# Chosen experts computed in expert 0's block, with a transposed first product: one core, float32

## The chip, the cores and the metric

One core of a Trainium2 chip. The metric is the device time of one execution in microseconds (us); less is better. All arithmetic is float32.

## The reference, cut to what matters

The program is a small model of 16 images with 548 tokens of 192 features each: patch embedding, two attention layers, a gated layer, and at the end a layer of nine experts. The change touches that last layer (and the place where its input is written out):

```python
D_MODEL, D_FF, N_EXPERTS = 192, 768, 9
xt = x.reshape(-1, d)                                   # 16*548 = 8768 tokens
route_prob = jax.nn.softmax(xt @ Ws + bs, axis=-1)
p, routes = jnp.max(route_prob, axis=-1), jnp.argmax(route_prob, axis=-1)
h = jax.nn.gelu(jnp.einsum('td,edf->tef', xt, W1) + b1, approximate=False)
out = jnp.einsum('tef,efd->ted', h, W2) + b2
common = out[:, 0, :]                                   # expert 0, for every token
sel = jnp.take_along_axis(out, routes[:, None, None], axis=1)[:, 0, :]
final = jnp.where((routes == 0)[:, None], common * scaling, pe * sel + (1.0 - pe) * common)
```

The kernel computes p times the chosen expert plus (1 - p) times expert 0 for every token, and adds the residual.

## The kernel before, in words

The layer is the function `experts` (L2121). It runs in four stages.

1. **`talking_heads`**, the attention layer before it, writes as it goes what the experts need. In its SP part, each image's normalised tokens go to the DRAM tensor `ex_tokens` with two DMAs (L1801, L1802), and their transpose to `ex_turned` with one (L1804). Its end waits until all of these have landed.
2. **Expert 0's block** (L2188 to L2419). For each image b, TensorE makes the first product with the weights `wz` as stationary operand, in pairs on the two halves of 64 partitions (L2389); ScalarE takes gelu, with the bias per partition (L2226); TensorE makes the second product (L2404); VectorE adds it, weighted, to the residual X (L2300); SP stores X to `ex_result` (L2209, L2210). VectorE counts on the side which token goes to which expert, and GpSimd scatters token numbers and weights into lists sorted by expert (L2267), which TensorE turns at the end of the block (L2418, L2419). ScalarE's queue loads the other experts' weights.
3. **`chosen_experts`** (L2442), a block of its own after a barrier. The sorted list is cut into 77 tiles of 128 slots (`NS = SLOT_TILES`), each of one expert. Per tile j: GpSimd gathers 128 token rows of `ex_tokens` by an indirect DMA (L2469, `fetch`); TensorE turns them (L2495); ScalarE copies them to `ce_xT` (L2543); first product with the tokens stationary, 384 columns per matmul (L2505); gelu over 128x768 in one instruction (L2547); TensorE turns the gelu output (L2514); VectorE copies it (L2558); second product (L2523); VectorE adds the bias (L2563) and multiplies by the token's weight (L2565); GpSimd adds the rows to `ex_result` by an indirect DMA (L2481).
4. A block of 16 DMAs that copies `ex_result` to the output (L2432, L2438).

Every engine executes its own list in order. A wait holds everything behind it on its engine. On GpSimd the loop over tiles is, with `fetch(j + 2)` at the head of turn j and the scatter of tile j at its end:

```python
for j in range(NS):
    if j + 2 < NS: fetch(j + 2)
    pool.wait_ge(scaled, j + 1)
    if j: pool.wait_ge(sent, 16 * j)
    pool.indirect_dma_start(result, ..., y[:, j % 2, :], None, compute_op=ALU.add)
```

On TensorE, turn j is `turn_tokens(j + 1)`, `turn_gelu(j)`, `first_product(j + 1)`, `second_product(j)` (L2529 to L2535).

## Time and profile before

| | us |
|---|---|
| median of 3 runs | 5069.28 (5063.53 to 5074.62) |
| the profiled execution, its own time | 5068.83 |
| its span | 5067.1 |
| expert 0's block, first to last matmul | 4268.1 to 4569.1 |
| chosen experts, first gather to last scatter | 4574.9 to 5034.8 |
| copy to the output | 5042.1 to 5067.1 |

### The profile page before, as it was taken

How to read it: one execution, taken by the hardware profiler on the slowest of the kernel's cores; microseconds unless marked ns; L12 is line 12 of the kernel's file. 1: busy time of each engine (PE TensorE's matmuls, PEld its weight loads, DVE VectorE, ACT ScalarE, POOL GpSimd, SP SyncE). 2: the span in 40 equal slices, each digit the busy share in tenths (PEclk: the TensorE clock that was granted, in tenths of full speed). 3: DMA queues.
4: the chain of work that ended last, by engine and by line, in shares of the span. 5: the costliest groups of instructions: out<-in, count | busy, mean ns of one | idle time of the engine just before them, and what ended most of it. 6: DMA issues, size and time to landing. Idle time of an engine off the chain costs nothing. (4 is left out here: it accounts for less than half of the span.)

```text
span 5067.1 us, 135444 instructions
## 1 busy us (share of the span) xinstructions
PE 4792.1 (95%) x55600; PEld 3890.5 (77%) x55600; DVE 2444.7 (48%) x7290; ACT 2087.0 (41%) x4626; POOL 1598.0 (32%) x2443
## 2 busy tenths in 40 slices
PE   3999998999949999999999999999999998999997
PEld 2566775666638888888888888888888887886775
DVE  3665554566635555554555455545554554322222
ACT  0443442455524544444444444444544443221221
POOL 0000001566633333333333333323333331323443
PEclk7999997899979999999999999999999999999998
DMA  3112110000000000000000000000000001631223
GB/s 86 25 25 48 35 35 6 1 1 1 1 17 2 9 2 9 9 9 2 9 9 6 6 9 9 6 5 9 9 2 9 9 9 37 113 56 31 35 35 78
DMA packets 79538, 103.10 MB, mean 20 GB/s; under 512 B 14667, under 2 KB 68246, under 8 KB 78679
## 3 DMA queue, kind: packets, MB, share of 16 engines
q1 hardware_dynamic: 42636, 57.46, 4.7%
q0 software_dynamic: 17392, 15.32, 2.1%
q10 hardware_dynamic: 18907, 21.66, 2.0%
q8 instruction: 454, 7.44, 0.6%
q14 instruction: 149, 1.22, 0.1%
HBM read 59.15 MB, written 41.53 MB: 20 GB/s over the span
## 5 line engine op out<-in xcount | busy, mean ns | idle before, releaser
L2096 PE MATMUL PS<-th_kT,th_qg 64*125 64x274 f32 x10560 | 1416.6, 400 | 0.0
L1823 POOL TENSOR_TENSOR th_qg<-th_qT,th_th 128x180 f32<-128x180 f32 x1760 | 846.0, 502 | 1683.6 <-PE PS L2096 1669.7
L2004 ACT ACTIVATE th_P<-PS 110x600 f32<-110x600 f32 x880 | 647.6, 736 | 1231.0 <-PE PS L2083 1231.0
L1930 DVE TENSOR_REDUCE th_nmx<-PS 125x1 f32<-125x548 f32 x880 | 641.4, 729 | 880.0 <-PE PS L2096 880.0
L2083 PEld LDWEIGHTS PS<-th_mixn,th_P 61*110 61x110 f32 x17600 | 980.4, 173 | 102.7 <-issue 24.6
L2096 PEld LDWEIGHTS PS<-th_kT,th_qg 64*125 64x125 f32 x10560 | 938.2, 184 | 142.3 <-POOL th_qg L1823 0.2
L2083 PE MATMUL PS<-th_mixn,th_P 61*110 61x60 f32 x17600 | 976.2, 254 | 2.6 <-ACT th_P L2004 1.8
L2014 ACT ACTIVATE th_P<-PS,th_nb 125x548 f32<-125x548 f32 x880 | 621.5, 706 | 106.6 <-DVE th_nb L1933 106.6
L1220 POOL TENSOR_SCALAR ga_P<-ga_P,ga_rw 110x110 f32<-110x110 f32 (+4 forms) x240 | 265.1, 1116 | 205.1 <-DVE ga_rw L1380 205.1
L2115 PE MATMUL PS<-th_P,th_v 110*32 110x90 f32 (+1 forms) x11520 | 261.9, 251 | 1.3 <-ACT th_P L2004 0.8
L2115 PEld LDWEIGHTS PS<-th_P,th_v 110*32 110x32 f32 x11520 | 241.2, 114 | 27.7 <-issue 26.7
L1933 DVE TENSOR_SCALAR th_nb<-th_nmx,th_b 125x1 f32<-125x1 f32 x880 | 240.0, 273 | 32.2
L1947 DVE TENSOR_SCALAR th_mixn<-th_mix,th_rs 125x60 f32<-125x60 f32 x880 | 225.0, 256 | 31.8
L2505 PE MATMUL PS<-ex_w,ce_xT 96*128 (+1 forms) x616 | 222.5, 504 | 1.4 <-ACT ce_xT L2543 0.6
L1440 ACT ACTIVATE ga_PT<-PS 110x440 f32<-110x440 f32 (+3 forms) x240 | 102.5, 427 | 245.0 <-PE PS L1521 243.1
L2481 POOL DMA_INDIRECT ex_result<-ce_y,ex_token_of x77 | 121.9, 1583 | 237.6 <-DVE ce_y L2565 237.6
L908 PE MATMUL PS<-pf_wK,pf_xT 64*110 64x456 f32 x960 | 195.1, 553 | 1.4 <-ACT pf_xT L799 1.4
L2014 ACT ACTIVATION_READ_ACCUMULATOR th_P<-PS,th_nb 125x1 f32 x880 | 178.1, 202 | 0.0
L2563 DVE TENSOR_TENSOR ce_y<-PS,ex_b 128x192 f32<-128x192 f32 x77 | 27.6, 358 | 300.4 <-PE PS L2523 296.5
L2505 PEld LDWEIGHTS PS<-ex_w,ce_xT 96*128 96x128 f32 (+1 forms) x616 | 112.2, 192 | 78.2 <-issue 14.9
L2523 PEld LDWEIGHTS PS<-ex_w,ce_hT 128*128 128x128 f32 x924 | 154.4, 190 | 21.7 <-issue 1.4
L2523 PE MATMUL PS<-ex_w,ce_hT 128*128 x924 | 163.0, 326 | 1.2 <-DVE ce_hT L2558 1.2
(324 smaller groups left out, 6409.6 us busy)
## 6 DMA issues: line engine op xcount, KB each, us to landing
pf_xT<-pf_spill SPq DMA_DIRECT2D x32, 412.5 KB, 5.4
ex_w<-in_L_ffn_W ACTq DMA_DIRECT2D x17, 576.0 KB
pf_spill<-pf_xT SPq DMA_DIRECT2D x16, 412.5 KB, 3.7
ex_turned<-th_rT SPq DMA_DIRECT2D x16, 412.5 KB, 3.1
ez_x<-ex_turned SPq DMA_DIRECT2D x32, 206.2 KB
ex_tokens<-th_xn SPq DMA_DIRECT2D x16, 330.0 KB
ex_result<-X SPq DMA_DIRECT2D x16, 330.0 KB
X<-in_txt ACTq DMA_DIRECT2D x3, 1320.0 KB
```

The source lines that it names most:

```text
L1220: pool.tensor_scalar(P[:, n % 4, u, 0:keys(t)], P[:, n % 4, u, 0:keys(t)], rw[:, n % 4, u:u + 1], None, ALU.mult).then_inc(scaled, 1)
L1823: ins = pool.tensor_tensor(qg[:, m % SB, :, 64 * s:64 * s + HQ].rearrange("p c (h n) -> p c h n", n=QH), qT[:, im % 2, :, at + s * QH:at + ...
L1930: dve.tensor_reduce(nmx[:, p:p + 1], PS[0:MR, bank:bank + 2, 0:HK], AX.XY, ALU.max, negate=True) \
L1933: dve.tensor_scalar(nb[:, p:p + 1], nmx[:, p:p + 1], b1[:, 0:1], b1[:, 0:1], ALU.subtract, ALU.add) \
L1947: dve.tensor_scalar(mixn[:, p], mix[:], rs[:, p:p + 1], None, ALU.mult).then_inc(scaled, 1)
L2004: act.activation(P2[:, :, :, at * QT:(at + 1) * QT].rearrange("p t h (s n) -> p s (t h) n", s=2), PS[0:R, MB:MB + 2, 0:VO].rearrange("p s ...
L2014: act.activation(P[:, p, 0:N].rearrange("p (a n) -> p a n", a=2), PS[0:MR, bank:bank + 2, 0:HK], ACT.Exp, bias=nb[:, p:p + 1], accum_out=r ...
L2083: ins = pe.matmul(PS[0:R, MB + s, t * HQ:(t + 1) * HQ], P[a, p, t * R:(t + 1) * R], mixn[a, p], start=True, stop=True)
L2096: ins = pe.matmul(PS[0:MR, bank + a, 0:HK], qg[s, p, c, 0:MR], kT[s, im % 2, c, :], start=c == 0, stop=c == NC - 1)
L2115: ins = pe.matmul(PS[32 * j:32 * j + 32, bank + hg // 2, hg % 2 * nq:(hg % 2 + 1) * nq], v[:, b % 2, t, h, :], P2[:, t, h, 0:nq], start=t ...
L2505: ins = pe.matmul(PS[:, 2 + a, 0:HF], xT[0:kin(c), c, :], w1[0:kin(c), e, c, a * HF:(a + 1) * HF], start=c == 0, stop=c == KC - 1)
L2523: ins = pe.matmul(PS[:, 6 + j % 2, 0:D], hT[:, f, :], w2[:, e, f, :], start=f == 0, stop=f == FC - 1)
```

## The change

The block `chosen_experts` is gone and its work stands in expert 0's block. What it does, part by part:

- `tokens` has rows of 384 values in place of 192: each chunk of 64 features stands twice, so that a turned tile has the same chunk in both halves of the partitions. In `talking_heads` ten DMAs per image write it, in runs of 64 values, in place of two.
- `w1` is laid out as `[128, E1, NC, FC // 2, 128]`: the lower 64 partitions hold the first half of the 768 hidden columns, the upper 64 the second half. `b1` is loaded as 54 rows and turned.
- The lists are turned after image 13 (`FLIP`), not at the block's end; TensorE and VectorE wait there for each other.
- Per tile, VectorE copies the expert's bias (128x6) and its w1 (128x1152) to the fixed buffers `cb` and `cw` (in `wz`), in `weigh`. The first product has weights as stationary operand (64x128, in pairs) and the turned tokens moving, 128 columns. ScalarE takes gelu in six instructions of 128x128 per tile, with the bias; their output is the stationary operand of the second product, without being turned and copied.
- The order of the calls in TensorE's and GpSimd's loops is as the diff shows.

The diff, cut to its core:

```diff
@@ talking_heads, SP
-                    sp.dma_start(rows_of[0:N - LAST].rearrange("(t r) d -> r t d", r=R), xn[:, 0:T - 1, :]).then_inc(saved, 16)
-                    sp.dma_start(rows_of[N - LAST:N], xn[0:LAST, T - 1, :]).then_inc(saved, 16)
+                    for a in range(2):
+                        for t in range(T):
+                            sp.dma_start(rows_of[t * R:t * R + rows(t), :, a, :],
+                                         xn[0:rows(t), t, :].rearrange("p (c d) -> p c d", c=NC)).then_inc(saved, 16)
@@ experts, scalar
+                def raise_chosen(act, j):
+                    act.wait_ge(cprod, j + 1)
+                    act.wait_ge(wcopied, j + 1)
+                    if j >= 2:
+                        act.wait_ge(vprod, j - 1)
+                    for f in range(FC):
+                        act.activation(ch[:, j % 2, f, :], PS[:, 2 + 2 * (j % 2) + f // 3, f % 3 * SL:(f % 3 + 1) * SL], ACT.Gelu,
+                                       bias=cb[:, j % 2, f:f + 1]).then_inc(cgelu, 1)
+                    for j in range(NS):
+                        act.wait_ge(xturned, j + 1)
+                        if j >= 2:
+                            act.wait_ge(cprod, j - 1)
+                        act.activation(cxT[:, j % 2].rearrange("p c n -> p (c n)"), PS[:, j % 2, 0:NC * SL], ACT.Copy).then_inc(xcopied, 1)
+                        if j:
+                            raise_chosen(act, j - 1)
@@ experts, gpsimd
+                    def pick(j):
+                        if j >= 2:
+                            pool.wait_ge(xturned, j - 1)
+                        pool.indirect_dma_start(cx[:, j % 2].rearrange("p c n -> p (c n)"), None, tokens,
+                                                bass.IndirectOffsetOnAxis(ap=token_of[:, j:j + 1], axis=0)).then_inc(gathered[j % 2], 16)
+
+                    pool.wait_ge(found, 1)
+                    pick(0)
+                    pick(1)
+                    pool.wait_ge(kept, 32 * B)
+                    for j in range(NS):
+                        if j + 2 < NS:
+                            pick(j + 2)
+                        pool.wait_ge(scaled, j + 1)
+                        if j:
+                            pool.wait_ge(sent, 16 * j)
+                        pool.indirect_dma_start(result, bass.IndirectOffsetOnAxis(ap=token_of[:, j:j + 1], axis=0), cy[:, j % 2, :], None,
+                                                compute_op=ALU.add).then_inc(sent, 16)
@@ experts, vector
+                    def weigh(j):
+                        x_of = dve.value_load(expert_of[0:1, j:j + 1], min_val=0, max_val=E1 - 1)
+                        if j >= 2:
+                            dve.wait_ge(cprod, j - 1)
+                            dve.wait_ge(cgelu, FC * (j - 1))
+                        dve.tensor_copy(cb[:, j % 2, :], b1[:, x_of, :])
+                        dve.tensor_copy(cw[:, j % 2].rearrange("p c f n -> p (c f n)"), w1[:, x_of].rearrange("p c f n -> p (c f n)")) \
+                           .then_inc(wcopied, 1)
+                    for j in range(NS):
+                        if j + 2 < NS:
+                            weigh(j + 2)
+                        x_of = dve.value_load(expert_of[0:1, j:j + 1], min_val=0, max_val=E1 - 1)
+                        dve.wait_ge(vprod, j + 1)
+                        if j >= 2:
+                            dve.wait_ge(sent, 16 * (j - 1))
+                        dve.tensor_tensor(cy[:, j % 2, :], PS[:, 6 + j % 2, 0:D], b2[:, x_of, :], ALU.add).then_inc(vcopied, 1)
+                        dve.wait_ge(vcopied, j + 1)
+                        dve.tensor_scalar(cy[:, j % 2, :], cy[:, j % 2, :], weight_of[:, j:j + 1], None, ALU.mult).then_inc(scaled, 1)
@@ experts, tensor
+                        if b == FLIP:
+                            pe.wait_ge(listed_in, 16)
+                            pe.wait_ge(rows_in, 16)
+                            pe.wait_ge(added, T * (b + 1))
+                            ...
+                    def turn_chosen(j):
+                        pe.wait_ge(gathered[j % 2], 16 * (j // 2 + 1))
+                        if j >= 2:
+                            pe.wait_ge(xcopied, j - 1)
+                        for c in range(NC):
+                            ins = pe.transpose(PS[:, j % 2, c * SL:(c + 1) * SL], cx[:, j % 2, c, :], ident[:])
+                        ins.then_inc(xturned, 1)
+                    def first_product(j):
+                        pe.wait_ge(xcopied, j + 1)
+                        pe.wait_ge(wcopied, j + 1)
+                        if j >= 2:
+                            pe.wait_ge(cgelu, FC * (j - 1))
+                        for i in range(FC // 2):
+                            for c in range(NC):
+                                for a in range(2):
+                                    s = slice(a * PC, (a + 1) * PC)
+                                    ins = pe.matmul(PS[:, 2 + 2 * (j % 2) + a, i * SL:(i + 1) * SL], cw[s, j % 2, c, i, :], cxT[s, j % 2, c, :],
+                                                    start=c == 0, stop=c == NC - 1)
+                        ins.then_inc(cprod, 1)
+                    def second_product(j):
+                        ...
+                        for f in range(FC):
+                            pe.wait_ge(cgelu, FC * j + f + 1)
+                            ins = pe.matmul(PS[:, 6 + j % 2, 0:D], ch[:, j % 2, f, :], w2[:, x_of, f, :], start=f == 0, stop=f == FC - 1)
+                        ins.then_inc(vprod, 1)
+                    pe.wait_ge(gelu, FC * B)
+                    turn_chosen(0)
+                    turn_chosen(1)
+                    first_product(0)
+                    pe.wait_ge(added, T * B)
+                    for j in range(NS):
+                        if j + 2 < NS:
+                            turn_chosen(j + 2)
+                        if j + 1 < NS:
+                            first_product(j + 1)
+                        second_product(j)
```

The copy to the output is written with other shapes, but its DMAs come out alike (16 runs of 6576 values, before and now).

How the instructions stand on two engines. First TensorE, one turn j of the loop over tiles before. Here `ce_x` is the gathered tile j+1 (L2495 turns it, and waits for the gather), `ce_h` the gelu output of tile j, `ce_xT` the turned tile j+1 and `ce_hT` the turned gelu output:

```order
L2495 MATMUL PS<-ident,ce_x 96x128 [waits tk_img_in1,tk_w_in]
L2495 MATMUL PS<-ident,ce_x 96x128
L2514 MATMUL PS<-ident,ce_h 128x128 [waits tk_filled,tk_zeroed]
L2514 MATMUL PS<-ident,ce_h 128x128 x5
L2488 TENSOR_LOAD ex_expert_of
L2488 ISA x2
L2505 ISA [waits tk_zeroed,tk_img_in1]
L2505 MATMUL PS<-ex_w,ce_xT 128x384
...
L2523 ISA [waits tk_step,tk_filled]
L2523 MATMUL PS<-ex_w,ce_hT 128x192
```

The same place in the change, in its own line numbers. `ex_cx` is now the gathered tile j+2, `ex_cxT` the turned tile j+1, and `ex_ch` the gelu output of tile j; the first row holds the wait for the gather:

```order
L2514 MATMUL PS<-ident,ex_cx 128x128 [waits pf_weighted,tk_added]
L2514 MATMUL PS<-ident,ex_cx 128x128 x2
L2526 MATMUL PS<-ex_cxT,ex_wz 128x128 [waits pf_kvown,pf_kvacc,pf_weighted]
L2526 MATMUL PS<-ex_cxT,ex_wz 128x128 x17
L2531 TENSOR_LOAD ex_expert_of
L2531 ISA x2
L2536 ISA [waits pf_kvown,pf_vsown]
L2536 MATMUL PS<-ex_w,ex_ch 128x192
```

The turning of the tokens stands at the head of the turn in both, but in the change it is that of the tile after the next; the six transposes of the gelu output are gone, and 18 matmuls of 128 columns stand where 4 of 384 did. (Names in brackets are of semaphores, which phases use again.)

Then GpSimd, one turn of its loop in the change, which repeats:

```order
L2311 DMA ex_cx<-ex_tokens,ex_token_of 128x384 [waits pf_wexp]
L2324 DMA ex_result<-ex_cy,ex_token_of 8896x192 [waits tk_placed,pf_filled]
```

and before:

```order
L2469 DMA ce_x<-ex_tokens,ex_token_of 128x192 [waits tk_img_in0]
L2481 DMA ex_result<-ce_y,ex_token_of 8896x192 [waits tk_text_in,tk_offset]
```

Here nothing moved: gather of tile j+2, then scatter of tile j, in both; only the gathered row is twice as long.

## Rows read from the trace of the kernel before

**Rows 1.** The page: busy time of each engine in the span

```profile
PE 4792.1 (95%) x55600; PEld 3890.5 (77%) x55600; DVE 2444.7 (48%) x7290; ACT 2087.0 (41%) x4626; POOL 1598.0 (32%) x2443
```

**Rows 2.** VectorE's bias add of the chosen experts: durations, first and last start

```profile
L2563 DVE TENSOR_TENSOR ce_y<-PS,ex_b x77: 357/358/359, 4592.4 to 5032.1; 128x192 f32<-128x192 f32 x77
```

**Rows 3.** Waits in 4600 to 5020: engine, line, awaited; us in total, times, longest

```profile
DVE ce_y L2563 <- PE PS L2523: 277.7, 71, 4.2
...
POOL ex_result L2481 <- DVE ce_y L2565: 214.0, 73, 3.4
...
PEld PS L2495 <- DMA ce_x<-ex_tokens,ex_token_of: 16.1, 40, 0.6
```

**Rows 4.** Timeline, one tile: start us, us, engine, line, op, [idle before <-releaser]

```profile
4801.43 0.82 PE L2514 MATMUL PS<-ident,ce_h 128*128 128x128 f32 x6
...
4802.15 2.84 PE L2505 MATMUL PS<-ex_w,ce_xT 96*128 x8
...
4804.40 0.99 POOL L2469 DMA_INDIRECT ce_x<-ex_tokens,ex_token_of  x1 [0.30 <-issue]
...
4804.83 2.12 PE L2523 MATMUL PS<-ex_w,ce_hT 128*128 x12
...
4807.06 0.42 PE L2495 MATMUL PS<-ident,ce_x 128*96 128x128 f32 x2
4807.09 0.36 DVE L2563 TENSOR_TENSOR ce_y<-PS,ex_b 128x192 f32<-128x192 f32 x1 [3.85 <-PE PS L2523]
...
4808.09 1.58 POOL L2481 DMA_INDIRECT ex_result<-ce_y,ex_token_of  x1 [2.69 <-DVE ce_y L2565]
...
4809.97 0.99 POOL L2469 DMA_INDIRECT ce_x<-ex_tokens,ex_token_of  x1 [0.30 <-issue]
```

**Rows 5.** Timeline of `talking_heads`, TensorE: matmuls paired on 64 partitions

```profile
2503.13 1.09 PE L2083 MATMUL PS<-th_mixn,th_P 61*110 61x60 f32 x20
2504.06 1.61 PE L2096 MATMUL PS<-th_kT,th_qg 64*125 64x274 f32 x12
2505.50 0.70 PE L2083 MATMUL PS<-th_mixn,th_P 61*110 61x60 f32 x12
```

**Rows 6.** Timeline: the first product at half clock, and the X stores

```profile
4569.74 0.45 SPq L2210 DMA_DIRECT2D ex_result<-X  x1
...
4578.87 5.48 PE L2505 MATMUL PS<-ex_w,ce_xT 96*128 x8 [0.56 <-ACT ce_xT L2543]
```

**Rows 7.** Stretches: length, busy PE, PEld, DVE, ACT, POOL, PEclk, DMA share, GB/s

```profile
4250.00:4255.00 5.00, 0.59 (x4) 0.28 (x2) 3.63 (x16) 0.00 (x0) 1.17 (x1) 0.91 0.00 0
4255.00:4263.00 8.00, 5.91 (x30) 5.51 (x30) 1.06 (x4) 1.14 (x2) 0.00 (x0) 0.50 0.37 105
4577.60:4588.60 11.00, 9.89 (x22) 5.61 (x23) 0.96 (x1) 1.46 (x3) 0.95 (x1) 0.50 0.06 18
4268.00:4272.00 4.00, 3.91 (x20) 3.03 (x22) 2.16 (x4) 0.72 (x1) 0.00 (x0) 0.61 1.15 274
4700.00:5000.00 300.00, 295.50 (x1450) 222.38 (x1448) 84.10 (x155) 62.01 (x104) 131.70 (x103) 1.00 0.23 35
...
5047.00:5052.00 5.00, 0.00 (x0) 0.00 (x0) 0.00 (x0) 0.00 (x0) 0.00 (x0) 0.50 1.07 316
```

**Rows 8.** VectorE's longest copy within SBUF, and GpSimd's scatter of the lists

```profile
L2332 DVE COPY ex_w<-ex_w x1: 531/531/531, 4295.0 to 4295.0; 110x711 f32<-110x711 f32 x1
...
L2267 POOL DMA_INDIRECT ex_listed<-ez_mine,ex_slot x80: 980/987/1317, 4371.6 to 4474.4; - x80
```

**Rows 9.** SP's waits: line <- awaited: us in total, times, longest

```profile
SPq L2188 <- DMA ex_result<-X: 2.8, 1, 2.8
```

**Rows 10.** The end of `talking_heads`, SP's queue, its first DMA of the next block

```profile
4255.88 0.28 SPq L1801 DMA_DIRECT2D ex_tokens<-th_xn  x1
...
4263.78 1.25 SPq L2194 DMA_DIRECT2D ez_x<-ex_turned  x2
```

**Rows 11.** DMA queues: packets, MB, share of 16 engines over the span

```profile
q1 hardware_dynamic: 42636, 57.46, 4.7%
```

More of the change, by code:

```diff
@@ L2147, in experts @@
         weight_of = sb("weight_of", [SL, SLOT_TILES])
+        b1 = sb("b1", [128, E1, FC])
+        b1_rows = sb("b1_rows", [E1 * FC, 128])
+        cx = sb("cx", [SL, 2, NC, 2 * PC])
+        cxT = sb("cxT", [128, 2, NC, SL])
+        cb = sb("cb", [128, 2, FC])
+        ch = sb("ch", [128, 2, FC, SL])
+        cy = sb("cy", [SL, 2, D])
+        cw = wz[:].rearrange("p c n -> p (c n)").rearrange("p (i c f n) -> p i c f n", i=2, c=NC, n=128)
+        NS = SLOT_TILES
         def sem(name):
@@ L2166, in experts @@
             every = tmp("every", [R, R])
-            total, earlier, *ahead = (w1[0:R, i].rearrange("p c n -> p (c n)")[:, j * NT * E1:(j + 1) * NT * E1]
-                                      .rearrange("p (t e) -> p t e", e=E1) for i in (E1 - 2, E1 - 1) for j in range(2))
+            total, earlier, *ahead = (w1[0:R, i].rearrange("p c i n -> p (c i n)")[:, 0:NT * E1]
+                                      .rearrange("p (t e) -> p t e", e=E1) for i in range(E1 - 4, E1))
             fill = tmp("fill", [R, JT])
@@ L2184, in experts @@
                                                                                     "done", "slotted"))
-            written, listed_in, flipped, found = sem("written"), sem("listed_in"), sem("flipped"), sem("found")
+            written, listed_in, flipped, found, rows_in = (sem(n) for n in ("written", "listed_in", "flipped", "found", "rows_in"))
+            gathered = [sem(f"gathered{i}") for i in range(2)]
+            sent, xturned, xcopied, wcopied, cprod, cgelu = (sem(n) for n in ("sent", "xturned", "xcopied", "wcopied", "cprod", "cgelu"))
+            vprod, vcopied, scaled = (sem(n) for n in ("vprod", "vcopied", "scaled"))
+            FLIP = 13
+            NW = 16 * (3 * E1 - 1)
             with nc.Block() as block:
@@ L2370, in _ @@
                     add(5)
+                    def weigh(j):
[6 more added lines that the diff above has]
+                           .then_inc(wcopied, 1)
                     for b in range(6, B):
                         prepare(b)
-                        add(b)
-                    dve.wait_ge(flipped, 1)
-                    dve.tensor_copy(token_of[:], PS[:, 0, 0:SLOT_TILES])
-                    dve.tensor_copy(weight_of[:], PS[:, 0, 256:256 + SLOT_TILES]).then_inc(found, 1)
+                        if b == B - 1:
+                            dve.wait_ge(hprod, FC * B)
+                            dve.wait_ge(w_all, NW)
+                            weigh(0)
+                            weigh(1)
+                        add(b)
+                        if b == FLIP:
+                            dve.wait_ge(flipped, 1)
+                            dve.tensor_copy(token_of[:], PS[:, 4, 0:NS])
+                            dve.tensor_copy(weight_of[:], PS[:, 4, 128:128 + NS])
+                            dve.tensor_copy(b1[:].rearrange("p e f -> p (e f)"), PS[:, 4, 256:256 + E1 * FC]).then_inc(found, 1)
+                            dve.wait_ge(found, 1)
+                    for j in range(NS):
[8 more added lines that the diff above has]
+                        dve.tensor_scalar(cy[:, j % 2, :], cy[:, j % 2, :], weight_of[:, j:j + 1], None, ALU.mult).then_inc(scaled, 1)
                 @block.tensor
@@ L2395, in _ @@
                             pe.wait_ge(routed, 4)
+                        if b == FLIP + 1:
+                            pe.wait_ge(found, 1)
                         for t in range(T):
@@ L2415, in _ @@
                             ins.then_inc(counted, 1)
-                    pe.wait_ge(listed_in, 16)
-                    pe.wait_ge(gelu, FC * B)
-                    pe.transpose(PS[:, 0, 0:SLOT_TILES], lists[:, :, 0], ident[0:SLOT_TILES, 0:SLOT_TILES])
-                    pe.transpose(PS[:, 0, 256:256 + SLOT_TILES], lists[:, :, 1], ident[0:SLOT_TILES, 0:SLOT_TILES]).then_inc(flipped, 1)
+                        if b == FLIP:
+                            pe.wait_ge(listed_in, 16)
+                            pe.wait_ge(rows_in, 16)
+                            pe.wait_ge(added, T * (b + 1))
+                            pe.transpose(PS[:, 4, 0:NS], lists[:, :, 0], ident[0:NS, 0:NS])
+                            pe.transpose(PS[:, 4, 128:128 + NS], lists[:, :, 1], ident[0:NS, 0:NS])
+                            pe.transpose(PS[:, 4, 256:256 + E1 * FC], b1_rows[:], ident[0:E1 * FC, 0:E1 * FC]).then_inc(flipped, 1)
@@ new lines, in turn_chosen @@
+                    def turn_chosen(j):
[12 more added lines that the diff above has]
+                            for c in range(NC):
+                                for a in range(2):
+                                    s = slice(a * PC, (a + 1) * PC)
+                                    ins = pe.matmul(PS[:, 2 + 2 * (j % 2) + a, i * SL:(i + 1) * SL], cw[s, j % 2, c, i, :], cxT[s, j % 2, c, :],
+                                                    start=c == 0, stop=c == NC - 1)
+                        ins.then_inc(cprod, 1)
@@ L2422, in experts @@
         nc.all_engine_barrier()
-        chosen_experts(k, ctx, w1, w2, b2, token_of, weight_of, expert_of, tokens, result)
-        whole = result[0:B * N].rearrange("n d -> (n d)").rearrange("(j p f) -> j p f", j=B, f=4 * D)
-        target = out.rearrange("b n d -> (b n d)").rearrange("(j p f) -> j p f", j=B, f=4 * D)
+        whole = result[0:B * N].rearrange("n d -> (n d)").rearrange("(j p f) -> j p f", j=B, p=48)
+        target = out.rearrange("b n d -> (b n d)").rearrange("(j p f) -> j p f", j=B, p=48)
```

134 lines of the change are left out of this document (16 added, 118 removed).

## The prediction

> **What bounds the kernel now.** I read the page first, then the stretch of the chosen experts: waits, then one tile of the timeline. TensorE is busy for 95% of the span [rows 1], but the change touches only the last tenth, so the share says nothing; what counts is the period of one tile in the loop over 77 tiles. VectorE's bias add starts at 4592.4 for the first tile and 5032.1 for the last [rows 2], so 439.7 us lie between them, 5.79 us a tile.
>
> Which wait ends last there? VectorE and GpSimd wait long, for TensorE and for VectorE, and that costs nothing by itself. TensorE waits too, 40 times, for the gather, 16.1 us in all [rows 3]. So TensorE is the bound, with the gather close behind it. The reader should see in the timeline of a tile [rows 4]:
> - TensorE: L2514 at 4801.43, L2505 at 4802.15, L2523 at 4804.83, and the next L2495 at 4807.06, back to back but for a small gap.
> - The loop behind it. L2523 starts at 4804.83, L2563 at 4807.09 (2.26 later), the scatter L2481 at 4808.09 (1.00 later), the next gather L2469 at 4809.97 (1.88 later: it stands behind the scatter on GpSimd). A gather issued at 4804.40 lets TensorE turn at 4807.06 (2.66 later).
>
> From the start of a second product to the turning of the tile gathered after its scatter is thus 2.26 + 1.00 + 1.88 + 2.66 = 7.80 us. Before the change this chain has two turns of TensorE's loop to run in: the gather after the scatter of tile j-2 is that of tile j+1, which TensorE wants in turn j. Two periods are 11.6 us, and the chain fits between them.
>
> **What the change does to that chain.** GpSimd's order stays: gather of j+2 behind scatter of j-1. TensorE's order does not: turn j now begins with turning tile j+2, where it was tile j+1. So turn j waits at its head for a gather that is issued only after the scatter of tile j-1, which needs the second product of turn j-1, just ended. The chain has no turn left to hide in, and the rest of TensorE's work of the turn (first product j+1, second product j) is queued behind the wait, though its operands are there. This is the step I put my forecast on: the period becomes the whole loop, one after the other.
>
> **The new period, step by step.**
> - Second product to turning, as above: 7.80. The instructions are the same ones.
> - The gather moves 1536 bytes a row in place of 768, 98 KB more. The copy to the output moves 316 GB/s [rows 7], by which that is 0.31 more. Bounds: nothing, and 0.6 if it ran at half that rate. I take 0.31.
> - Three transposes: six took 4802.15 - 4801.43 = 0.72 [rows 4], so 0.36.
> - First product: 18 matmuls of the code are 36 rows of the trace, 18 pairs on the two halves of the partitions, with 128 weight columns and 128 moving ones. The attention layer has such pairs: 20 rows (10 pairs) of 110 weight columns and 60 moving ones took 2504.06 - 2503.13 = 0.93, 0.093 a pair; 12 rows (6 pairs) of 274 moving columns took 2505.50 - 2504.06 = 1.44, 0.24 a pair [rows 5]. Scaled to 128, the first gives 0.108 by its weight columns, the second 0.112 by its moving columns. 18 x 0.11 = 1.98.
> - VectorE's copy of w1, 128x1152 within SBUF: 711 columns took 0.53 [rows 8], so 0.86 by proportion. It runs while GpSimd prepares the scatter. GpSimd's indirect DMA on lists took 0.987 as a rule and 1.317 at most, that one beside VectorE's work [rows 8]. So 0 to 0.33; I take 0.10, since the overlap is partial.
>
> At full clock: 7.80 + 0.31 + 0.36 + 1.98 + 0.10 = 10.55 us. TensorE's own work gets less: six transposes (0.72) go, L2505's 2.68 (4804.83 - 4802.15) becomes 1.98, one transpose more is 0.12; 1.3 us a tile. 4.46 are left (0.36 + 1.98 + L2523's 2.12 [rows 4]). That gain is in the sum and dwarfed there. VectorE's copy of the gelu output (L2558) and ScalarE's six gelus in place of one are hidden by the gap in which TensorE now waits; were the gap gone, ScalarE's six would have to fit in 4.46.
>
> One rule of the Trainium skill speaks against the scatter more sharply ("SBUF — State Buffer", "SBUF: two separate sides"): a float32 copy within SBUF on VectorE locks GpSimd out of a shared port, so that descriptors wait for the whole instruction. By it the full 0.86 could come on top, a period of 11.3 and not 10.55; the row's largest excess, 0.33, is what the trace supports.
>
> **The clock.** TensorE will now stand idle 5.5 us or more in every period (1.00 + 1.88 + 2.66 and the extra). After 5 us with only 0.59 us of matmuls (4250 to 4255) the granted clock stood at 0.50, half of 2.4 GHz, for the next 8 us of work; after the gap before the chosen experts it stood at 0.50 for 11 us; at the start of expert 0's block it was back after 3 us (0.61 over 4 us is 0.9 us at full) [rows 7]. At half clock the first product L2505 took 5.48 against 2.84 [rows 6, 4], all of it doubled. So TensorE's 4.46 us of a period begin at half clock. If the clock returns t us into the work, the period is 10.55 + t/2: t = 3 gives 12.05, never returning 15.0. I take t = 5, since the dense pairs resemble the start of expert 0's block more than the rest: **13.0 us**.
>
> **The edges.**
> - First bias add. Before: 4592.4. Now no barrier: the first tiles are turned behind the block's last matmul, but the gather of tile 2 waits for X's last store, issued from 4569.74 to 4570.2 [rows 6] and landed 2.8 later [rows 9], then 2.66 + 0.31, then 0.36 + 1.98 + 2.26: about 4580.6, and with part of it at half clock 4582.8. That is 9.6 earlier.
> - The turning at image 13 makes TensorE wait for VectorE's last add (some 0.4, with the way there and back 1.1) and three transposes (0.36): an estimate of +1.5.
> - The end of `talking_heads`. Ten DMAs in runs of 256 bytes start where two did, at 4255.88, and the next block's first DMA is at 4263.78 [rows 10]. The queue's packets take 4.7% x 16 x 5067 / 42636 = 0.089 us each at 1.3 KB [rows 11]; 3288 runs on 16 engines make 18 us by that, and 2.7 us by bytes at 316 GB/s. So 0 to +13; I take +8, nearer to the count. In the images before, these DMAs have over 100 us to land.
> - Together these cancel (-0.1): the first bias add stands where it stood.
> - 74 periods follow (tiles 1 to 74 wait for a gather): 74 x 13.0 = 962.0. The last two need none: 1.98 + 2.12 + 2.12 = 6.2. In all 968.2 in place of 439.7: +528.5. The end after it, scatter, barrier and copy, is unchanged.
>
> The profiled execution took 5068.8, 0.5 below the median of the runs. **5068.8 + 528 = 5597 us**, about 10% slower.
>
> **The rivals.**
> 1. *The clock stays high* (or returns at once). For it: pairs filled the array at 4268 and the clock came within 3 us. Against: every gap of 5 us in the trace lost it. 74 x 10.55 + 6.2 - 2.2 (first tile warm) = 784.7, so +345: 5414.
> 2. *The clock stays low* all through, or the clock comes late. For: 8 and 11 us at 0.50 [rows 7]. 74 x 15.0 + 12.4 + 2 = 1124.4, +685: 5754.
> 3. *Weight loads do not hide behind the matmul of the same half.* Each pair would take twice 0.11, the first product 1.98 more, the period near 15.0, and the time 5597 + 74 x 2.0 = 5745. Against it: pairs with 60 moving columns come every 0.093 us, no more than their weight load [rows 5]. The Trainium skill ("TensorE: Matmul & The Clock Gate", "Part 3: Packing small matmuls — row/col tiling") says that a load overlaps a running matmul only in another row group; by that rule this rival is the case, and rows 5 speak against it.
> 4. *Faster.* If the gather of tile j+2 had landed before turn j, TensorE would run its 4.46 us back to back: 76 x 4.46 = 339, 101 less than 439.7, and 2 less at the first tile: 4966. The point from which it decides is whether a gather may be issued before the second product of the previous turn has been scattered. For it: the trace before shows the gather nearly hidden. Against it: in GpSimd's list the gather stands behind that scatter, word for word.
>
> **How the numbers follow.** Forecast (clock comes back part of the way, 5510 to 5690) 0.58. Rival 1 0.13, rival 2 0.18, rival 3 0.06, rival 4 0.04, no change by opposite sums 0.01. The range reaches from rival 1 to rivals 2 and 3: 5400 to 5760. About 0.2% (10 us) is what a measurement of this kernel can tell from no change; faster by more than that 0.04, within it 0.01, slower 0.95.
>
> **What would show it.** In the profile after: TensorE idle before the transposes of `ex_cx`, released by the gather, 74 times and 5 us or more; the bias adds of VectorE 12 to 14 us apart; GpSimd's scatter and the next gather 1.9 us apart and on the chain that ended last; the granted clock between 0.5 and 1 in the chosen experts, not 1.00; the first product's 36 rows in about 2 us where the clock is 1.00. The prediction is wrong if TensorE's idle time before those transposes is small, or if the period is under 10 us.

## The result, and the profile after

The changed kernel takes **5660.61 us** (median of 8 runs, 5643.35 to 5663.84). The kernel before, run beside it, takes 5074.26 us (8 runs, 5063.53 to 5085.88). The ratio is 1.1148 (95% interval 1.1130 to 1.1165): 11.5% slower. The side, the mechanism and the range of the prediction held; the predicted 5597 us is 63 us short.

The profiled execution took 5666.28 us, its span is 5664.6 us, against 5067.1 before: 597.5 us more. First the page, the busy time of each engine (before: [rows 1]):

```profile
PE 4932.9 (87%) x57372; PEld 4076.1 (72%) x57372; DVE 2440.9 (43%) x7368; ACT 2160.5 (38%) x5011; POOL 1598.9 (28%) x2442
...
PEclk6999997999699999999999999999998987777777
```

TensorE is busy for more time than before and for a smaller share. The second line is the granted clock in 40 slices of the span, in tenths: in the last seven, nearly all of them the chosen experts, it reads 7.

VectorE's bias add dates the tiles, as in [rows 2]; the second row is the scatter, the third VectorE's new copy of a tile's weights (durations in ns least/median/most, then first and last start):

```profile
L2458 DVE TENSOR_TENSOR ex_cy<-PS,ex_b x77: 357/358/359, 4610.4 to 5626.7; 128x192 f32<-128x192 f32 x77
L2324 POOL DMA_INDIRECT ex_result<-ex_cy,ex_token_of x77: 1547/1590/1742, 4611.4 to 5630.1; - x77
L2434 DVE COPY ex_wz<-ex_w x77: 760/760/962, 4586.8 to 5608.1; 128x1152 f32 x77
```

From the first bias add to the last are now 1016.3 us, where it was 439.7. Of the 597.5 us of the two spans 576.6 are in this loop.

The waits in 4620 to 5600 (us in total, times, longest), against [rows 3]:

```profile
DVE ex_cy L2458 <- PE PS L2536: 829.3, 72, 11.6
...
PE PS L2514 <- DMA ex_cx<-ex_tokens,ex_token_of: 444.8, 72, 6.4
```

VectorE's wait costs nothing by itself. The second row is the bound: TensorE waits for the gather in each of the 72 turns of this window, 6.2 us each, where it was 40 times and 16.1 us in all. One turn of the timeline, the same places as in [rows 4]:

```profile
5006.04 0.36 DVE L2458 TENSOR_TENSOR ex_cy<-PS,ex_b 128x192 f32<-128x192 f32 x1 [11.58 <-PE PS L2536]
...
5007.03 1.59 POOL L2324 DMA_INDIRECT ex_result<-ex_cy,ex_token_of  x1 [10.79 <-DVE ex_cy L2460]
...
5007.39 0.76 DVE L2434 COPY ex_wz<-ex_w 128x1152 f32 x1
5008.92 0.98 POOL L2311 DMA_INDIRECT ex_cx<-ex_tokens,ex_token_of  x1 [0.31 <-issue]
...
5012.09 0.90 PE L2514 MATMUL PS<-ident,ex_cx 128*128 128x128 f32 x3 [6.20 <-DMA ex_cx<-ex_tokens,ex_token_of]
...
5012.92 4.21 PE L2526 MATMUL PS<-ex_cxT,ex_wz 64*128 64x128 f32 x36
...
5017.06 2.50 PE L2536 MATMUL PS<-ex_w,ex_ch 128*128 x12
...
5019.70 0.36 DVE L2458 TENSOR_TENSOR ex_cy<-PS,ex_b 128x192 f32<-128x192 f32 x1 [11.56 <-PE PS L2536]
```

Read from start to start, each step released by the one above it: bias add to scatter 0.99, scatter to the next gather 1.89, gather to the turning 3.17, turning 0.83, first product 4.14, second product to the next bias add 2.64; in all 13.66. None of these steps runs beside another. The chain of waits from 5000 to 5028 says the same, in shares of that stretch:

```profile
by line: PE PS L2526 32.6%; DMA ex_cx<-ex_tokens,ex_token_of 22.1%; PE PS L2536 17.5%; POOL ex_result L2324 11.9%; PE PS L2514 6.4%; issue 5.1%; DVE ex_cy L2458 2.6%; DVE ex_cy L2460 2.4%; DVEq L2458 0.4%
```

And the clock: the whole loop, then pieces of the turn above (columns as in [rows 7]):

```profile
4600.00:5600.00 1000.00, 545.82 (x3728) 483.53 (x3728) 115.89 (x294) 157.51 (x513) 189.61 (x147) 0.75 0.12 22
```

```profile
5012.10:5017.10 5.00, 5.00 (x40) 4.45 (x40) 0.00 (x0) 0.49 (x1) 0.00 (x0) 0.50 0.01 3
5017.10:5019.60 2.50, 2.46 (x14) 2.16 (x12) 0.00 (x0) 1.66 (x6) 0.00 (x0) 0.89 0.00 0
```

After 6.2 us without work TensorE runs its next 5.0 us at half of 2.4 GHz: the turning and the whole first product. Only the second product gets most of the full clock.

Where the 597.5 us are, by markers that both traces have:

| stretch | predicted | measured |
| --- | --- | --- |
| before the last attention tile of `talking_heads` | 0 | +17.6 |
| from there to the next block's first DMA (ten token DMAs) | +8 | +7.2 |
| expert 0's block (turning at image 13) | +1.5 | +1.7 |
| its last matmul to the first bias add | -9.6 | -8.5 |
| first to last bias add, 77 tiles | +528.5 | +576.6 |
| the end | 0 | +2.9 |

Most of the +17.6 in the first line is no part of the change: the first attention tile starts at 1547.0 where it started at 1533.7, so 13.3 us of it are there before any edited instruction has run (the first of the new token DMAs starts at 1764.5). The same is seen between kernels whose code up to there is the same. Experiment 8 is the kernel before with nothing changed ahead of the chosen experts; its first and last attention tiles start at 1545.6 and 4253.8, in the kernel before at 1533.7 and 4238.8, both with line L2083.

The last are 15.0 us apart with one and the same code. Among the executions of the changed kernel and its variants below the same marker lies between 4235.0 and 4263.6. So a single profiled span says nothing about 10 or 20 us here; the experiments are read by the loop's own length, which leaves that stretch out.

### The profile page after: what moved, and what is told of

The parts are those of the page before. It is cut to its first block and busy times, and to the rows that moved or that the text cites. A ratio compares the mean times of both kernels' runs of the same rounds, so it can differ in the third digit from the quotient of the medians.

```text
span 5664.6 us, 139340 instructions
## 1 busy us (share of the span) xinstructions
PE 4932.9 (87%) x57372; PEld 4076.1 (72%) x57372; DVE 2440.9 (43%) x7368; ACT 2160.5 (38%) x5011; POOL 1598.9 (28%) x2442
## 5 line engine op out<-in xcount | busy, mean ns | idle before, releaser
L2514 PE MATMUL PS<-ident,ex_cx 128*128 128x128 f32 x231 | 68.4, 434 | 461.5 <-DMA ex_cx<-ex_tokens,ex_token_of 457.2
L2458 DVE TENSOR_TENSOR ex_cy<-PS,ex_b 128x192 f32<-128x192 f32 x77 | 27.6, 358 | 866.1 <-PE PS L2536 862.4
L2514 PEld LDWEIGHTS PS<-ident,ex_cx 128*128 128x128 f32 x231 | 38.4, 210 | 483.5 <-DMA ex_cx<-ex_tokens,ex_token_of 479.0
L2324 POOL DMA_INDIRECT ex_result<-ex_cy,ex_token_of x77 | 123.0, 1597 | 812.2 <-DVE ex_cy L2460 809.5
L2526 PE MATMUL PS<-ex_cxT,ex_wz 64*128 64x128 f32 x2772 | 320.6, 422 | 0.3 <-ACT ex_cxT L2268 0.3
L2526 PEld LDWEIGHTS PS<-ex_cxT,ex_wz 64*128 64x128 f32 x2772 | 298.1, 324 | 25.6 <-issue 25.0
L2268 ACT ACTIVATE ex_cxT<-PS 128x384 f32<-128x384 f32 x77 | 37.7, 491 | 592.6 <-PE PS L2514 592.6
L2240 ACT ACTIVATE ex_ch<-PS,ex_cb 128x128 f32<-128x128 f32 x462 | 127.8, 375 | 279.7 <-PE PS L2526 279.7
```

The source lines that it names most:

```text
L2324: pool.indirect_dma_start(result, bass.IndirectOffsetOnAxis(ap=token_of[:, j:j + 1], axis=0), cy[:, j % 2, :], None, compute_op=ALU.add).t ...
L2526: ins = pe.matmul(PS[:, 2 + 2 * (j % 2) + a, i * SL:(i + 1) * SL], cw[s, j % 2, c, i, :], cxT[s, j % 2, c, :], start=c == 0, stop=c == NC - 1)
```

## The experiments

The first question is the mechanism. **Theory A** is that of the prediction: the wait for the gather of tile j+2 at the head of turn j makes the loop one serial chain. Its rivals are that the new products or the new copy cost the time, and that the clock does. Experiments 1 to 4 ran on one chip beside 16 runs of the kernel before (median 5077.65 us), 5 to 8 on another beside 17 (5071.72 us).

### 1. The turning behind the products

```diff
                     for j in range(NS):
-                        if j + 2 < NS:
-                            turn_chosen(j + 2)
                         if j + 1 < NS:
                             first_product(j + 1)
                         second_product(j)
+                        if j + 2 < NS:
+                            turn_chosen(j + 2)
```

> The change with one line moved: TensorE turns tile j+2 behind second_product(j), no longer ahead of first_product(j+1). Theory A (the head-of-turn wait for the gather makes the loop serial): the chain from second product j-1 to the turning (5.0 of the 13.65 us period plus the gather) now runs beside a whole turn of TensorE's work; two periods must hold 10.6 us, so the period falls to 5.3 to 5.8 us, granted clock 1.00, time 5030 to 5080. Theory B (the period comes from the chain's own length or the clock, wherever the turning stands): it stays above 10 us, time above 5400.

Measured: 5106.57 us (7 runs), ratio 1.0069 (1.0041 to 1.0098). Two lines moved on one engine give back 554 of the 586 us; 0.7% of loss against the kernel before remain, where I had expected 5030 to 5080 us. The loop:

```profile
L2458 DVE TENSOR_TENSOR ex_cy<-PS,ex_b x77: 356/358/359, 4592.9 to 5062.6; 128x192 f32<-128x192 f32 x77
```

469.7 us, 6.18 a tile (469.7 / 76), against 13.37 by the same count. That is theory A, but the period is above the 5.3 to 5.8 that I had expected. Two of its waits in 4620 to 5040 give part of the reason:

```profile
PE PS L2526 <- ACT ex_cxT L2268: 38.9, 67, 0.6
PE PS L2514 <- DMA ex_cx<-ex_tokens,ex_token_of: 33.1, 51, 1.4
```

The gather still comes late by 33.1 us. And I had overlooked that the first product now follows at once behind the turning of its own tile, so that ScalarE's copy to `ex_cxT` stands between them: 0.58 us in every turn. Another part is the clock, which I had expected at 1.00 throughout. Two stretches (columns as in [rows 7]):

```profile
4620.00:4880.00 260.00, 215.54 (x2212) 188.19 (x2208) 68.37 (x174) 87.83 (x302) 119.67 (x87) 1.00 0.28 51
4890.00:5040.00 150.00, 124.72 (x1130) 112.21 (x1126) 34.51 (x88) 44.91 (x154) 60.43 (x44) 0.88 0.25 45
```

The first 49 steps from one bias add to the next, up to 4885, are 5.96 us in the mean. The next 24 are by turns 5.33 and 8.23 to 8.35, 6.82 in the mean: in every second turn part of the products runs at half clock. That makes some 20 us, (6.82 - 5.96) x 24. Why it begins at 4885 stays open.

### 2 and 3. Three and four slots for the gathered tiles

The order on TensorE stays that of the change. The gather is issued three and four tiles ahead, the further slots lie in `ez_x`, which is free by then. With four slots:

```diff
-            gathered = [sem(f"gathered{i}") for i in range(2)]
+            gathered = [sem(f"gathered{i}") for i in range(4)]
...
-                        if j >= 2:
-                            pool.wait_ge(xturned, j - 1)
+                        if j >= 4:
+                            pool.wait_ge(xturned, j - 3)
...
+                    pool.wait_ge(hprod, FC * B)
+                    for j in range(2, 4):
+                        pick(j)
...
-                        if j + 2 < NS:
-                            pick(j + 2)
+                        if j + 4 < NS:
+                            pick(j + 4)
```

> TensorE's order as in the change; the gather runs three tiles ahead instead of two (third slot in space that expert 0's block has left), so that it is issued one scatter earlier. Theory A: same as e1 by the same chain, two periods hold 6.0 us of chain and 4.5 us of TensorE's work, period 5.3 to 5.8, time 5030 to 5080. Theory B: above 5400.

> Four slots, the gather four tiles ahead. Theory A: the gather has always landed, TensorE runs its own work back to back: period 4.5 us (0.36 + 1.98 + 2.12), or 4.4 to 4.7 if GpSimd's own loop (scatter 1.6, gather 1.3, wait for the scatter to land) is the bound; time 4960 to 5000, faster than before the change. Rival C (the transposed first product with VectorE's copy of w1, or ScalarE's six gelus, costs more than it saves once the gather is out of the way): period 5.8 or more, time above 5070.

Measured, three slots: 5056.82 us (10 runs), ratio 0.9969 (0.9950 to 0.9988). Four slots: **4991.03 us** (4 runs, 4981.87 to 4998.0), ratio 0.9828 (0.9794 to 0.9862). Both lie where theory A had put them. The loop, with three slots and then with four:

```profile
L2466 DVE TENSOR_TENSOR ex_cy<-PS,ex_b x77: 356/358/360, 4589.1 to 5010.6; 128x192 f32<-128x192 f32 x77
```

```profile
L2466 DVE TENSOR_TENSOR ex_cy<-PS,ex_b x77: 356/357/359, 4606.7 to 4959.6; 128x192 f32<-128x192 f32 x77
```

421.5 us with three (5.55 a tile), 352.9 with four (4.64; the last two tiles are shorter, all others take 4.68). With four slots the stretch 4650 to 4950 and one tile of TensorE read:

```profile
4650.00:4950.00 300.00, 300.00 (x3274) 280.19 (x3272) 100.64 (x258) 137.34 (x448) 173.03 (x128) 1.00 0.35 65
```

```profile
4803.10 0.49 PE L2522 MATMUL PS<-ident,ex_cx 128*128 128x128 f32 x3
...
4803.52 2.28 PE L2534 MATMUL PS<-ex_cxT,ex_wz 64*128 64x128 f32 x36
...
4805.73 2.22 PE L2544 MATMUL PS<-ex_w,ex_ch 128*128 x12
...
4807.79 0.49 PE L2522 MATMUL PS<-ident,ez_x 128*128 128x128 f32 x3
```

TensorE has no gap, and the clock is 1.00. This is rival 4 of the prediction, made real by two more buffers: every other piece of the change is in this kernel (the copy of the weights, 18 products, six gelus, the gather of 1536 bytes), and it is 86.6 us faster than the kernel before. So none of those pieces costs the 586 us; the distance of the gather does. Here VectorE's copy and ScalarE's gelus are hidden by TensorE's own 4.64 us.

### 4. The gap filled

How much of the serial period is the clock? 22 matmuls of the identity by itself, into columns that nothing reads, go ahead of the turning. They are added work, and the wait that they stand behind is one that is met already.

```diff
                     for j in range(NS):
+                        if 1 <= j and j + 2 < NS:
+                            pe.wait_ge(xcopied, j + 1)
+                            for i in range(22):
+                                pe.matmul(PS[:, j % 2, NC * SL:NC * SL + 128], ident[:], ident[:], start=True, stop=True)
                         if j + 2 < NS:
                             turn_chosen(j + 2)
```

> The change, and TensorE multiplies the identity by itself 22 times (128 columns, some 4.9 us at full clock) into unused columns while it would wait for the gather. The chain stays as it is. Theory A with the clock's part: granted clock 1.00, period 10.6 to 11.0 us instead of 13.65, time 5440 to 5480. Rival D (the clock has no part, half of the work's length is something else): period 13.65 or more.

Measured: 5468.23 us (4 runs), ratio 1.0772 (1.0738 to 1.0806). A kernel with some 1600 matmuls more is 192 us faster than the changed one. The loop, a stretch of it, and one turn:

```profile
L2458 DVE TENSOR_TENSOR ex_cy<-PS,ex_b x77: 356/357/359, 4605.6 to 5432.8; 128x192 f32<-128x192 f32 x77
```

```profile
4650.00:4950.00 300.00, 266.00 (x2563) 252.98 (x2563) 42.62 (x108) 58.08 (x189) 69.90 (x54) 0.99 0.15 28
```

```profile
4801.95 0.55 PE L2514 MATMUL PS<-ident,ex_cx 128*128 128x128 f32 x3 [1.19 <-DMA ex_cx<-ex_tokens,ex_token_of]
4802.43 2.28 PE L2526 MATMUL PS<-ex_cxT,ex_wz 64*128 64x128 f32 x36
4804.64 2.22 PE L2536 MATMUL PS<-ex_w,ex_ch 128*128 x12
4806.69 5.08 PE L2548 MATMUL PS<-ident 128*128 128x128 f32 x44
4813.01 0.55 PE L2514 MATMUL PS<-ident,ex_cx 128*128 128x128 f32 x3 [1.24 <-DMA ex_cx<-ex_tokens,ex_token_of]
```

The chain is untouched, TensorE still waits for the same gather, and the clock is 0.99; it falls once, in one turn of 13.3 us in which the wait is 1.88 and not 1.2. Without the last two steps, 6.3 us together, the period is (827.2 - 6.3) / 74 = 11.09 us, just above the 10.6 to 11.0 that I had expected; for the changed kernel it is (1016.3 - 6.3) / 74 = 13.65. So of its 13.65 us 2.56 are the clock (189 us over the loop), and 11.09 the serial chain at full clock. Neither cause alone gives the result: the clock falls because the chain leaves a gap.

### 5 and 6. One and three operations more on the chain

Does the period follow the chain? VectorE multiplies its result by 1.0 once, or three times, each waited for, ahead of the scatter.

```diff
+                        for i in range(3):
+                            dve.tensor_scalar(cy[:, j % 2, :], cy[:, j % 2, :], 1.0, None, ALU.mult).then_inc(again, 1)
+                            dve.wait_ge(again, 3 * j + i + 1)
```

> The change, and one more multiplication by 1.0 on VectorE between the bias add and the scaling of each tile, 0.36 us longer chain. Theory S (the period is the sum of the chain, TensorE's work and a fixed loss by the clock): period 13.65 + 0.36 = 14.0. Theory L (the clock's rises and falls hold the period at a step: what is added to the gap is won back at the rise): period still 13.65, within 0.05.

> As before with three more multiplications, 1.1 us longer chain. Theory S: period 14.75. Theory L: still 13.65, or a jump by more than what was added; not 14.75.

Measured, one profiled run each: 5672.27 us with one, 5663.27 us with three. The times of the changed kernel itself reach from 5643 to 5666, so it is the loops that are compared. The loops, with one and then with three:

```profile
L2459 DVE TENSOR_TENSOR ex_cy<-PS,ex_b x77: 357/358/359, 4615.9 to 5632.5; 128x192 f32<-128x192 f32 x77
```

```profile
L2459 DVE TENSOR_TENSOR ex_cy<-PS,ex_b x77: 357/358/358, 4605.5 to 5623.4; 128x192 f32<-128x192 f32 x77
```

1016.6 and 1017.9 us, and 1016.3 in the changed kernel. Three operations lengthen the chain by 0.85 us a turn, which over 74 turns would be 63 us; the loop grew by 1.6. With three operations the timeline and the clock of a turn show where the time came back:

```profile
4804.28 0.90 PE L2518 MATMUL PS<-ident,ex_cx 128*128 128x128 f32 x3 [7.01 <-DMA ex_cx<-ex_tokens,ex_token_of]
4805.11 3.65 PE L2530 MATMUL PS<-ex_cxT,ex_wz 64*128 64x128 f32 x36
4808.69 2.22 PE L2540 MATMUL PS<-ex_w,ex_ch 128*128 x12
```

```profile
4804.30:4806.30 2.00, 2.00 (x13) 1.67 (x15) 0.00 (x0) 0.49 (x1) 0.00 (x0) 0.50 0.00 0
4806.30:4808.30 2.00, 2.00 (x26) 2.00 (x24) 0.00 (x0) 0.00 (x0) 0.00 (x0) 0.57 0.00 0
4808.30:4811.00 2.70, 2.61 (x22) 2.19 (x18) 0.00 (x0) 1.66 (x6) 0.00 (x0) 1.00 0.00 0
```

TensorE is idle 7.0 us, 0.8 more than in the changed kernel. In return the first product takes 3.65 in place of 4.21 and the second 2.22 in place of 2.50, 0.84 in all. The clock came back earlier, counted from the start of the work: the later the work starts, the less of it runs at half clock. That is **theory L**: the moment at which the clock returns does not move with the start of TensorE's work, and that holds the period at 13.65. A period that followed the chain would have shown 13.95 and 14.5; both are excluded.

The start of experiment 6's loop shows how it comes to this. The first bias adds (VectorE, L2459) start at 4605.51, 4619.58, 4633.39, 4647.11, 4660.88 and 4674.56: 14.07, 13.81, 13.72, 13.77 and 13.68 us apart. In these five steps the first product takes 3.95, 3.81, 3.74, 3.65 and 3.62 (PE, L2530). So the longer chain does lengthen the first turns; each such turn starts later against the clock's return and loses less of its products to half clock, until the period stands at 13.65.

### 7. The gap filled, and three operations more

> The kernel e4_fill_gap (TensorE busy with multiplications of the identity in the gap, clock at 1.00, period 11.09) with the same three more multiplications on VectorE. Both theories: the clock has no steps to give here, so the chain's 1.1 us show in full, period 12.2; if the longer idle rest lets the clock fall, more than 13.

The two edits above in one kernel. Measured, one run: 5641.6 us. The loop, a stretch, and a turn of TensorE with its clock:

```profile
L2459 DVE TENSOR_TENSOR ex_cy<-PS,ex_b x77: 357/358/359, 4602.3 to 5602.4; 128x192 f32<-128x192 f32 x77
```

```profile
4700.00:5000.00 300.00, 251.30 (x2108) 238.67 (x2108) 51.57 (x154) 47.82 (x155) 57.02 (x45) 0.88 0.13 24
```

```profile
4810.62 0.55 PE L2518 MATMUL PS<-ident,ex_cx 128*128 128x128 f32 x3 [2.16 <-DMA ex_cx<-ex_tokens,ex_token_of]
4811.09 3.73 PE L2530 MATMUL PS<-ex_cxT,ex_wz 64*128 64x128 f32 x36
4814.75 2.35 PE L2540 MATMUL PS<-ex_w,ex_ch 128*128 x12
```

```profile
4810.60:4813.00 2.40, 2.38 (x25) 2.22 (x27) 0.00 (x0) 0.49 (x1) 0.00 (x0) 0.72 0.01 3
4813.00:4815.00 2.00, 2.00 (x19) 1.78 (x18) 0.00 (x0) 0.14 (x1) 0.00 (x0) 0.50 0.00 0
```

The last two steps take 6.8 us here, so the mean period is (1000.1 - 6.8) / 74 = 13.42 us, 2.33 above experiment 4 for 0.85 us of added chain. It is a mixture of two kinds of turn. 69 of the 74 are like the one shown, 13.54 in the mean. The gap that the filling leaves has grown from 1.2 to 2.2 us, and the clock is lost: in the turn shown the work begins at full clock (0.72 over the first 2.4 us), and the clock falls to 0.50 about 1 us after it has begun. From turn to turn the fall moves, from the start of the work to at most 1.6 us into it: like the return in experiment 6, it does not keep step with the work. Against the chain at full clock plus the operations, 11.09 + 0.85 = 11.94, such a turn is 1.6 us too long, and the products account for it: 3.73 in place of 2.28 and 2.35 in place of 2.22.

In the other five turns the clock does not fall, and the bias adds are 11.72 to 11.96 us apart. One of them, from the bias add at 4683.67 to that at 4695.51, 11.84 us, with the stretch around its products:

```profile
4690.94 2.28 PE L2530 MATMUL PS<-ex_cxT,ex_wz 64*128 64x128 f32 x36
```

```profile
4690.00:4702.00 12.00, 9.81 (x95) 9.33 (x95) 2.34 (x7) 2.15 (x7) 2.57 (x2) 1.00 0.14 27
```

These five give what the run was made for: where the clock stays at 1.00, the added operations show in full in the period, 11.94 by the sum and 11.86 measured in the mean. Of what I had expected both cases are in the trace, the full price in five turns and the fallen clock in 69.

### 8. The kernel before, with the gather four tiles ahead

Experiment 3 differs from the kernel before by the whole change, above all the new products, and by the distance of the gather. This one has the distance alone.

```diff
-    x = sb("x", [SL, 2, D])
+    x = sb("x", [SL, 4, D])
...
-            fetch(0)
-            fetch(1)
+            for j in range(4):
+                fetch(j)
...
-                if j + 2 < NS:
-                    fetch(j + 2)
+                if j + 4 < NS:
+                    fetch(j + 4)
```

> The kernel before the change with its gather four tiles ahead in place of two, nothing else. It tells what the transposed first product is worth by itself, beside e3_four_slots (period 4.64). Theory A (before, TensorE's own 5.57 us bound the tile and the gather added the rest): period 5.55 to 5.65, 5052 to 5065 us; the new products and the missing transposes are then worth 0.9 to 1.0 us a tile, some 70 us. Rival: the gather was the bound before and the old products would run as fast as the new ones: period 5.0 or less.

Measured: 5059.36 us (12 runs), ratio 0.9972 (0.9956 to 0.9988). The loop, and a stretch of it:

```profile
L2563 DVE TENSOR_TENSOR ce_y<-PS,ex_b x77: 356/358/358, 4607.2 to 5029.0; 128x192 f32<-128x192 f32 x77
```

```profile
4700.00:5000.00 300.00, 300.00 (x1510) 233.68 (x1509) 88.23 (x162) 64.05 (x108) 138.12 (x109) 1.00 0.23 36
```

421.8 us, 5.55 a tile, with TensorE busy throughout, as theory A had it. So the wait for the gather cost the kernel before 0.24 us a tile, 18 us, near the 16.1 of [rows 3]. And what the change is made of, the transposed product, is a gain of 5.55 - 4.64 = 0.91 us a tile, 69 us, in a loop in which TensorE doesn't wait. The whole times, 4991 against 5059 us, taken on two chips, agree.

## Why the prediction was right, and where it was short

**The main step held.** "Turn j waits at its head for a gather that is issued only after the scatter of tile j-1": TensorE waited 74 times of 74 (457.2 us in all from 4580 on, at most 6.4), and moving the turning behind the products (experiment 1) or gathering further ahead (3) takes most or all of the wait away, and the loss with it. The chances lay right: slower had 0.95, and the time is in the forecast's case, with the clock back part of the way.

**The period: 13.0 predicted, 13.65 measured.** The terms, with what the timelines of experiment 4 (full clock) and of the changed kernel show:

| term | predicted | measured |
| --- | --- | --- |
| second product to bias add | 2.26 | 2.36 |
| bias add to scatter | 1.00 | 0.99 |
| scatter to the next gather, with the port | 1.98 | 1.89 |
| gather of 1536 bytes a row to the turning | 2.97 | 3.12 to 3.17 |
| three transposes | 0.36 | 0.48 |
| first product | 1.98 | 2.21 |
| sum at full clock | 10.55 | 11.09 |
| the clock | 2.5 | 2.56 |

- The mechanism was right, and **the terms of the sum at full clock were sized low**, by 0.54 us: as a sum, 0.54 x 74 = 40 of the 48 us by which the loop is longer than predicted (the rest is the clock's 0.06 and the rounding of 13.05 to 13.0). As a cause this is not shown: by experiments 5 and 6 the period does not follow this sum upwards, and whether it follows it down from 11.09 was not tried. The largest term is the first product. I scaled a pair of rows by the larger of its weight columns and its moving columns, 0.11 us; 18 pairs took 2.21 (experiments 3 and 4), 0.123 a pair.
- The gather is next: 2.66 became 3.12 to 3.17, so twice the bytes a row added 0.5, near the upper bound of 0.6 and not the 0.31 that I took. Three transposes took 0.48 to the start of the first product, more than half of what six take. The second product took 2.36 to the bias add in place of 2.26, its own rows 2.22 in place of 2.12; why stays open.
- **The clock** was the term with the widest bounds, and came out nearest. I took half clock for 5 us of work; the rows show 0.50 from 5012.1 to 5017.1. That is partly luck: I chose t = 5 by a likeness to another stretch, and my picture of the clock (it returns so many us after the work starts) was wrong, as experiment 6 shows: there it came back sooner after the start. By my sum a chain of 11.4 or 11.9 us at full clock would have given 13.9 or 14.4 us; experiments 5 and 6 have such chains and show 13.65.
- **The port.** The scatter took 1.59 us as a median and 1.74 at most with VectorE's copy of 0.76 beside it, and 1.58 before, without one. I had put 0.10 and allowed 0.33. The rule that I weighed ("SBUF — State Buffer", "SBUF: two separate sides"), in the Trainium skill, would have made the scatter wait for the whole copy, 0.76 more; neither the scatter nor the gather behind it shows that.

**Rival 3** (weight loads that don't hide) is out: 18 pairs in 2.21 us leave no room for another 1.98. Yet I had read it too widely from the Trainium skill ("TensorE: Matmul & The Clock Gate", "Part 3: Packing small matmuls — row/col tiling"). The rows alternate between the two halves of the partitions, so each load can lie beside a matmul in the other half, which the rule allows. The first product never loads the same half twice in a row, so its 2.21 us agree with the rule, and the rival should not have been given a time of its own by it. The filling of experiment 4 does not agree: its 44 rows use all 128 partitions, each with a load of its own, and came every 0.115 us (5.08 / 44), with the loads busy for 5.04 us of that; loads and matmuls of the same rows of the array ran side by side.

**The edges** together were -0.1 predicted, and +3.3 with the end, the stretch ahead of the chosen experts (+17.6) aside. That stretch has its own scatter, as shown above. SP's ten token DMAs were the vaguest of them, 0 to 13 with 8 taken:

```profile
4275.49 8.51 SPq L1803 DMA_DIRECT2D ex_tokens<-th_xn  x10
4284.05 0.55 SPq L1806 DMA_DIRECT2D ex_turned<-th_rT  x1
4288.57 1.29 SPq L2210 DMA_DIRECT2D ez_x<-ex_turned  x2
```

The marker came 7.2 us later. The mechanism is not the one that I priced, though. It is less the landing of 3288 runs, for which at most 4.0 us are left (from the end of SP's last issue, 4284.6, to 4288.57), than SP, which needs 8.51 us to issue ten DMAs where two took 0.28 and 0.45. From the first token DMA to the end of SP's last issue it is 9.1 us, 3.0 before, so 6.1 of the 7.2; the first of the ten starts 2.0 later after the marker, and the wait behind the last issue is 0.9 shorter. Not tried: the same bytes in fewer DMAs, and five slots in the ring.

## What to carry to other kernels

When a step moves ahead in one engine's list, count the distance in turns between the producer's issue and the consumer's wait on every engine, and not only on the one that was edited: here TensorE wanted a tile one turn earlier, GpSimd kept its order, and a chain that had two turns to run in had one. Lengthen the ring before, or together with, such a move; two more buffers of 196 KB turned an 11.5% loss into a 1.7% gain. And a wait on TensorE can cost more than its length, since the work behind it may run at half clock: a filling of useless matmuls was worth 192 us, and the ring with four slots 670.

## What had not been expected of the hardware

- **A serial loop's period can stand still while its chain grows.** 1016.3, 1016.6 and 1017.9 us for 77 tiles, with 0, 0.3 and 0.85 us more on the chain of each turn. Work that was put on the critical path cost nothing beyond the first turns, because the clock then returned sooner after the start of the work. Experiment 1 in its second part stands near the same figure, there for two tiles: 5.33 and some 8.3 us. Taking 0.85 us off such a chain might bring as little; that way round was not tried.
- **The clock can fall in the middle of the work.** In most turns of experiment 7 TensorE began at full clock after 2.2 us of idleness and fell to 0.50 in its work, in the one shown about 1 us into it (0.72 over 2.4 us is 1.06 us at full and the rest at half); in one of the other five it had been idle 2.03 us and stayed at 1.00, and with 1.2 us of idleness (experiment 4) it stayed at full clock in all turns but one. The length of one wait does not settle it: experiment 1 lost the clock in every second turn from 4885 on, with waits of 1.1 to 1.2 and 0.6 us. What decides it the runs don't show.
- **SP's time to issue a DMA depends on its form.** Those of 256-byte runs took 0.82 us each as a median (160 of them), 1.91 at most; the single one before took 0.28.
- **A profiled execution moves by 15 to 29 us in a part that no edit touches**, the stretch up to the last attention tile, in which the granted clock from 1378 to 1530 was 0.81 in the kernel before and 0.71 in experiment 8, with the same code. Of the 15.0 us between these two, 11.9 are there already at the first attention tile (1533.7 against 1545.6). What decides it stays open.
